# Expert-block numbers read ahead without a range check, and a new order of TensorE's last work, in a graph and mixture-of-experts kernel

**Profiler page.** How to read it: one execution, slowest core, us unless ns; L and a number is a source line. 1 busy time by engine, 2 the same in 40 slices (tenths; PEclk the granted TensorE clock), 3 DMA queues, 4 the chain that set the end, 5 groups by cost and what they waited for, 6 DMA issues and landing times.

```text
span 524.1 us, 7630 instructions
## 1 busy us (share of the span) xinstructions
PE 474.5 (91%) x2638; PEld 329.2 (63%) x2638; DVE 221.9 (42%) x561; ACT 166.0 (32%) x363; POOL 191.0 (36%) x201
## 2 busy tenths in 40 slices
PE   2798899989999997989999999999999999999492
PEld 2343457768565653856578778777777877657061
DVE  4789961312443547342120023320137775354126
ACT  2799672222211116321150042320345133121100
POOL 3103000191502601790516805051164196803072
PEclk9999999999999998999999999999999999999866
DMA  5999999969999779758108000300041049287875
GB/s 124 404 423 421 424 409 359 337 249 321 390 411 422 263 298 418 265 193 289 73 2 269 11 1 0 104 1 3 15 112 36 1 155 321 90 259 251 286 206 184
DMA packets 36598, 115.30 MB, mean 220 GB/s; under 512 B 6496, under 2 KB 6557, under 8 KB 28111
## 3 DMA queue, kind: packets, MB, share of 16 engines
q1 hardware_dynamic: 34318, 112.22, 59.0%
q0 software_dynamic: 2240, 2.57, 1.9%
HBM read 105.76 MB, written 9.01 MB: 219 GB/s over the span
## 4 chain that ended last, share of the span: by engine, by line
PE 80%; issue 6%; POOL 4%; DVE 4%; DMA 2%; ACT 2%; DVEq 1%; SPq 1%; POOLq 0%
PE ps L1500 16%; PE ps L1502 14%; PE ps L1501 14%; PE ps L1524 10%; PE ps L1859 9%; PE ps L1585 5%; PE ps L1975 2%; POOL got L749 2%; PE ps L1704 2%; PE ps L1947 2%; PE ps L1508 1%; DMA got<-y_dram,slot_u 1%; POOL piece_lo L677 1%; DMA y_dram<-ybuf 1%; PE ps L1762 1%
## 5 line engine op out<-in xcount | busy, mean ns | idle before, releaser
L1524 PE MATMUL ps<-ring,sel_att 128*32 128x512 f32 x512 | 66.9, 609 | 5.8 <-DMA ring<-in_L_gnn_basis_dram 2.2
L1500 PE MATMUL ps<-piece_hi,ht_hi 128*125 128x512 f32 x140 | 56.1, 401 | 0.8 <-PE ps L1502 0.6
L1501 PE MATMUL ps<-piece_lo,ht_hi 128*125 128x512 f32 x140 | 55.1, 394 | 0.0
L1502 PE MATMUL ps<-piece_hi,ht_lo 128*125 128x512 f32 x140 | 55.1, 394 | 0.0
L1007 DVE SCALAR_TENSOR_TENSOR u_lo<-ps,gates,u_hi 125x512 fp32r<-125x512 f32 x20 | 15.0, 751 | 94.1 <-ACT u_hi L1408 94.1
L676 POOL CAST piece_hi<-piece_raw 128x512 fp32r<-128x512 f32 x28 | 19.9, 709 | 92.9 <-issue 68.7
L677 POOL TENSOR_TENSOR piece_lo<-piece_raw,piece_hi 128x512 fp32r<-128x512 f32 x28 | 37.6, 1342 | 12.9 <-issue 10.7
L857 DVE TENSOR_SCALAR oh_n<-iota_n,keys 125x626 f16<-125x626 f16 x100 | 38.5, 385 | 8.1 <-PE ps L1585 6.1
L1859 PE MATMUL ps<-u_hi,cf 125*125 125x512 f32 x100 | 39.9, 399 | 1.3 <-PE ps L1502 1.3
L1859 PE MATMUL ps<-u_lo,cf 125*125 125x512 f32 x100 | 39.4, 394 | 0.0
L1585 PE MATMUL ps<-oh_n,oh_m 125*128 125x313 f16 x200 | 31.4, 314 | 4.4 <-DVE oh_m L858 4.4
(11 more groups left out here) (323 smaller groups left out, 969.9 us busy)
## 6 DMA issues: line engine op xcount, KB each, us to landing
ring<-in_L_gnn_basis_dram SPq DMA_DIRECT2D x64, 1024.0 KB, 9.3
w_home<-in_L_ffn_W_sp_dram SPq DMA_DIRECT2D x27, 256.0 KB, 3.9
w_home<-in_L_ffn_W_fq_dram SPq DMA_DIRECT2D x24, 256.0 KB, 3.1
rel_dram<-stag SPq DMA_DIRECT2D x16, 256.0 KB, 8.4
w_raw<-rel_dram SPq DMA_DIRECT2D x8, 512.0 KB, 6.7
piece_raw<-in_L_mix_Wkqv_dram SPq DMA_DIRECT2D x3, 1024.0 KB, 10.3
y_dram<-ybuf SPq DMA_DIRECT2D x12, 256.0 KB, 4.5
piece_raw<-in_L_mix_W_dram SPq DMA_DIRECT2D x2, 1024.0 KB, 10.3
```

The costliest lines, as they stand in the source:

```text
L1500: pe.matmul(target, a_hi, b_hi, start=first, stop=False, skip_group_check=skip)
L1501: pe.matmul(target, a_hi, b_lo, start=False, stop=False, skip_group_check=skip)
L1502: return pe.matmul(target, a_lo, b_hi, start=False, stop=last, skip_group_check=skip)
L1524: last = pe.matmul(ps[32 * c:32 * c + 32, rel_bank(ch), :], sel_att[:, ch // CHUNKS, g].rearrange("p r q -> p (r q)"), ring[slot][:, c * D ...
```

**Old kernel.**

| what | us |
|---|---|
| median of the timed runs | 525.56 |
| the profiled execution, its time / its span | 526.13 / 524.1 |
| mean granted TensorE clock, share of full | 0.974 |
| TensorE: last hidden tile ends / last sort product of the second bank ends | 480.2 / 485.2 |
| shared expert's first half: 6 products ahead of `sort_rows(1, 3)`, 6 behind it | 481.22 to 482.42, 483.18 to 484.36 |
| last block tile's products end | 501.4 |
| first gather starts / sixth (second bank's first) starts | 498.50 / 507.05 |
| first write of `out` is issued | 517.25 |

**Task.**

```python
def _bank_residual(x2, Wr, br, W1, b1, W2, b2):      # x2: [625, 512], E = 8, FF = 128
    probs = softmax(x2 @ Wr + br)
    expert = argmax(probs); gate = probs[expert]
    # every row goes to its expert:
    h = gelu(x2[row] @ W1[expert] + b1[expert])
    out = h @ W2[expert] + b2[expert]
    return out * gate
...
xn2 = layernorm(x)
shared = gelu(xn2 @ Ws1 + bs1) @ Ws2 + bs2
x = x + shared + _bank_residual(xn2, ..._sp) + _bank_residual(xn2, ..._fq)
```

**Change tried.** SyncE's reading of the block numbers becomes a function of its own (`load_numbers`), which leaves out the range check at run time. Those of tiles 4 to 12 are all read in one place, ahead of the load of tile 4, instead of each just ahead of its own load. The first bank's block tiles 5 and 6 move from behind hidden tiles 17 and 18 to the places just ahead of the second bank's fourth and fifth sort products, and the shared expert's first layer (first half), which stood there, goes behind all block tiles. ScalarE's and VectorE's copies and the order in which the PSUM banks are passed on follow.

```diff
-        for j in range(NY):
+        for j in range(NY - 2):
             TURN += [("h", 2 * NT + 2 + j), ("o", j)]
-        TURN += [("h", 4 * NT - 1), ("c", 1)] + [("o", j) for j in range(NY, 2 * NY)] + [("e", t) for t in range(NT)]
+        TURN += [("h", 4 * NT - 3), ("h", 4 * NT - 2), ("h", 4 * NT - 1), ("c", 1)] + [("o", j) for j in range(NY - 2, 2 * NY)] + [("e", t) for t in range(NT)]
...
+            expert_of = {}
+            def load_numbers(j):
+                b, i = divmod(j, NY)
+                at, count = b * NB + 4 * i, y_rows(j) // SB
+                _, expert_of[j] = nc.values_load_multi_w_load_instructions(
+                    block_ei[0:1, at:at + count], engines=[mybir.EngineType.SP], min_val=0, max_val=E - 1,
+                    skip_runtime_bounds_check_because="VectorE limits each number to 0 .. E - 1 where it makes it")
             def load_w2(j):
...
-                b, i = divmod(j, NY)
-                at, count = b * NB + 4 * i, y_rows(j) // SB
-                _, experts = nc.values_load_multi_w_load_instructions(
-                    block_ei[0:1, at:at + count], engines=[mybir.EngineType.SP], min_val=0, max_val=E - 1)
-                for c, expert in enumerate(experts):
-                    sp.dma_start(w2_home[HOME[j]][:, c, :], w2_of[b][bass.ds(expert, 1), :, :].rearrange("e f n -> f (e n)")
+                for c, expert in enumerate(expert_of[j]):
+                    sp.dma_start(w2_home[HOME[j]][:, c, :], w2_of[j // NY][bass.ds(expert, 1), :, :].rearrange("e f n -> f (e n)")
                                  ).then_inc(w2_in[HOME[j]], 16)
             for j in range(3):
+                load_numbers(j)
                 load_w2(j)
             for n in range(UNIT[1, 1, 4] + 1, len(UNITS) - 1):
                 load_unit(n)
-            load_w2(3)
-            load_w2(2 * NY - 1)
+            for j in (3, 2 * NY - 1):
+                load_numbers(j)
+                load_w2(j)
             load_unit(len(UNITS) - 1)
+            for j in range(4, 2 * NY - 1):
+                load_numbers(j)
             load_w2(4)
             load_w2(5)
             store_block(0)
...
@@ VectorE
-                if m in (2 * NT + 3, 2 * NT + 5, 2 * NT + 7):
+                if m in (2 * NT + 3, 2 * NT + 5):
                     take_block(m - 2 * NT - 2)
+            take_block(5)
             rest_of_rows(1, NT - 1)
@@ ScalarE
-            take_block(6)
             gated_rows(1, 3)
             gated_rows(1, 4)
+            take_block(6)
             take_sorted(1)
...
-            shared_row(0)
             for j in range(8, 2 * NY, 2):
                 take_block(j)
+            shared_row(0)
             shared_row(1)
@@ TensorE
-                if 0 <= j < NY:
+                if 0 <= j < NY - 2:
                     block_tile(j)
-            shared(0, 0, 2)
+            block_tile(5)
             sort_rows(1, 3)
-            shared(0, 2, KT)
+            block_tile(6)
             sort_rows(1, 4)
             for j in range(NY, 2 * NY):
                 block_tile(j)
+            shared(0, 0, KT)
             shared(1, 0, KT)
```

**Predicted.** TensorE was to bound the kernel until the last sort product at 485.2 us, then SyncE's program. With the readings moved, the first gather starts some 8.5 us sooner: 8.5 us off, 517.0 us, range 513.5 to 521.5.

**Effect.** Faster: a run takes 1.4% less time than it did.

| | before | after |
|---|---|---|
| median of the timed runs, us | 526.92 | 519.43 |
| lowest to highest, us | 525.28 to 528.78 | 518.45 to 520.59 |
| span of the profiled execution, us | 524.1 | 516.5 |
| mean granted TensorE clock | 0.974 | 0.990 |

The ratio of after to before is 0.9858, with a 95% interval of 0.9811 to 0.9904: 7.5 us off, by the interval 5 to 10. Every ratio in this document is over runs in the fast state alone, and in the experiments it is not the quotient of the two medians beside it, which lies within 0.004 of it and inside the same interval.

The account below looks back on a forecast made before the run.

Parts of the forecast that it names:

- its rival: Rival for SyncE's half alone: a good part comes from TensorE's new order, this half gives 4 to 5 us; no chance given.
- When SyncE takes over: End of the kernel before: TensorE bounds until the last sort product ends at 485.2 us, SyncE's program from there on.
- The readings fit into SyncE's wait: Ahead of load 4: nine unchecked readings, estimated 1 us each, fit about into SyncE's 8.4 us wait for TensorE.
- the danger that the prediction named: Nine readings at 2.9 us take 26 us, load 4 goes out at 469, time about 531 us; slower by over 1%: 0.04.
- TensorE's last sort product two us sooner: TensorE: last hidden tile ends 2 us sooner, at 478.2; the sort ends near 483 instead of 485.2 us.
- The store: First bank's last store: goes out at 485, lands at about 490, so the first gather starts some 8.5 us sooner.
- The second bank's tiles: They end near 489 us, stores land by 496; the second bank's gathers follow at once, the last issued by 505.2.
- The last term: End of the kernel: the second bank's last gather has landed by 511 us instead of 519.1.

**Why the prediction was right, and where its sum was off.**

The forecast was 517.0 us, 8.5 us off, from moving the reading of block numbers out of SyncE's late program; measured were 519.43 us, 7.5 us off (ratio 0.9858, 0.9811 to 0.9904).

**The main cause.** Before, the end of the kernel hung on SyncE. It spent 5 us for each block tile late in the kernel: 1.9 us to issue four weight loads, 0.4 us for a store, and 2.7 to 2.9 us to read and check four block numbers. The first bank's last store stood at the end of that program and went out 8 us after TensorE's last sort product; the first bank's five gathers waited for it, and the second bank's five stand behind these. With SyncE's half of the change alone, engines in the old order, the kernel took 519.05 us against 527.40 (ratio 0.9813, 0.9768 to 0.9858; the medians alone divide to 0.984), the whole gain. With the new order of the engines alone it took 527.20 against 527.40 (ratio 0.9997, 0.9962 to 1.0032), nothing that can be measured. These two runs tell the cause from its rival.

**It isn't TensorE's clock.** The mean granted clock of the profiled run rose from 0.974 to 0.990 of full speed, about as much as the time fell. But at the same mean clock of 0.978 a run of the kernel before took 526.98 us, and one with SyncE's half of the change alone 518.77.

**When SyncE takes over: earlier than forecast.** The prediction had TensorE bound the kernel until the last sort product at 485.2 us, and SyncE only from there. Between 466 and 494 us SyncE's waits in the trace before come to 1.4 us in all (us in total, times, longest us):

```profile
SPq L574 <- PE ps L1975: 1.0, 1, 1.0
SPq L559 <- DVE ybuf L1158: 0.4, 1, 0.4
```

So SyncE ran at its own pace for some 20 us before that product. This fits the run with the new order alone: the product came 2.0 us sooner from the first bank's block tile 0 on, and the time stayed.

**The readings fit into SyncE's wait: right.** Nine readings, at an estimated 1 us each for which the prediction named no row, were to fit into an 8.4 us wait; they took 6.7 us, and the load behind them waited for TensorE all the same.

**Checks or place: either is nearly enough.** The prediction didn't part the two. Unchecked but each just ahead of its load, the kernel took 521.01 us (ratio 0.9844, 0.9795 to 0.9894). Checked but ahead, it took 522.00 (0.9865, 0.9817 to 0.9913). Both had the engines' new order, which alone had 72.2 us from the first bank's block tile 0 to the end; they had 68.4 and 67.0, and the full change 66.8. The two don't add up, because each already brings SyncE nearly level with TensorE. The second run also settles the danger that the prediction named, that nine readings at full price would push the weight load for block tile 4 behind its use and cost 5 us: even with the checks they took 16 us where 26 were feared, and that load went out 7 us ahead of its use. Most of the difference is that a register load of four numbers took 0.86 us there and not the 1.65 us of the late one.

**TensorE's last sort product two us sooner: right, and worth next to nothing.** It ended 2.0 us sooner from block tile 0 on (32.4 against 34.4), as forecast. But the second bank's results are wanted by GpSimd only once the first bank's five gathers are through. With the readings moved, the old order had the end of the stretch at 66.2 us and the new one at 66.8. The new order moves block tiles 5 and 6, and with them the first bank's last store, 5.5 us later (from 29.0 to 34.4), and it takes GpSimd's wait for the second bank's last store from 6.11 to 0.36 us. One cancels the other. A difference of 0.6 us between two traces is not one that these runs can show.

**What was off: terms of the sum.** The store was taken to land in 4.84 us, as before; the one that counts took 6.06. While it was under way the DMA engines moved 387 GB/s, against 339 during the 4.84 us before, and the weight loads of block tiles 11 and 12 had gone out 2.5 us apart, against 5.3. That they compete is likely and was not tried. The second bank's tiles were to end near 489 us and their stores to land by 496. They ended at 491.7, after TensorE had waited 2.54 us for the weights of block tile 12, and GpSimd could go on only at 498.72. Hardly anything was lost by that, as its first five gathers had just ended (a wait of 0.36 us). The last term is the end. The forecast itself had the last rows landed at 511 instead of 519.1 us, which is 8.1 us, and summed 8.5. They landed at about 510.9, an estimate from the median landing time, but that no longer ends the kernel. The first bank's rows land at 502.6, and VectorE then adds them, the products and the second bank's rows in three rounds of 3.1 us each, one behind the other; the last of these additions starts at 511.37. The prediction named no such round. Before, VectorE was nearly as late as the last gather: its last addition followed the landing at 519.10, and without that wait it could have started about 0.1 us sooner (an estimate from the same 3.1 us for a round).

From the start of block tile 0 on the stretch became 6.6 us shorter and not 8.5. The other 1.0 us between the two profiled spans (7.6 us) lies ahead of that tile, where TensorE's instructions are the same. There the clock fell once in the kernel before, to a mean of 0.83 from 200 to 210 us, after TensorE had been busy for 1.5 of the 3 us from 203 on; in the kernel after it stayed at 1.00. So that part isn't a gain of the change, and it is luck that it brings the difference of the two spans nearer to the forecast.

The Trainium skill, "DMA: Bandwidth & Descriptors", section "Issuing engines are not separate DMA queues", calls the sequencer's time to initiate a DMA "usually small relative to the DMA itself". For one DMA the trace before agrees: a weight load kept SyncE for 0.5 us, against a median of 3.1 us from issue to landing. What held the end was the sum on one engine, four loads, a store and a reading, 5 us for each tile.

**What to carry to other kernels.**

An engine that does no arithmetic can set the end: look at the gap between its DMA issues, multiply it by how many stand ahead of the one that everything waits for, and look since when that engine has not waited for anyone. Register loads and their range checks count there; put them where that engine waits anyway, or leave out checks for numbers that are limited where they are made, and expect, where one of the two already brings that engine level with the others, little more from the second. Before moving work of the bottleneck engine, ask whether the consumer behind it is free: here two us sooner at the sort met a queue of gathers.

**What the runs showed of the hardware that was not expected.**

SyncE's load of three or four numbers from SBUF into registers has no fixed price. In the kernel before it took 293 to 1653 ns (duration ns min/median/max, first and last start us, for all and for three stretches):

```profile
L574 SPq TENSOR_LOAD <-block_ei x14: 293/740/1653, 422.4 to 488.5; - x14
...
L574 SPq TENSOR_LOAD <-block_ei x3: 297/304/503, 422.4 to 429.7; - x3
...
L574 SPq TENSOR_LOAD <-block_ei x4: 812/1152/1637, 459.8 to 473.4; - x4
...
L574 SPq TENSOR_LOAD <-block_ei x1: 1653/1653/1653, 488.5 to 488.5; - x1
```

A DMA issued just before doesn't decide it: the two of 297 and 304 ns stood behind four weight loads each. All five from 1426 ns up stood behind a store, but in the kernel with unchecked readings in place one behind a store took 873 ns. Nine of them in a row, with a DMA share of 0.13, took 0.86 us each for the most part, after the first two of 0.30. What makes the price was not tried. The Trainium skill, "DMA: Bandwidth & Descriptors", section "Latency and other measured facts", gives about 600 ns as the floor of a `tensor_load`; here the least was 293 ns, and the measurement decides.

A range check cost about 0.25 us for each number (147 ns of register arithmetic, 18 ns of assertion and the gaps between), 1 us for four. And each weight load at an address from a register kept SyncE for 0.5 us (1.88 us for four), so that even without any reading a tile's load and store hold it for 2.3 us.

TensorE paid twice for late weights in the kernel before: it waited, and then ran slower. In the trace before it waited 2.78 and 4.35 us for the weights of block tiles 11 and 12, and from 494 to 502 us its granted clock was 0.50, the lower level of 1.2 GHz. The last tile's six products, before and after:

```profile
499.45 1.93 PE L1975 MATMUL ps<-w_last,sorted_h 128*32 128x512 f32 x6
```

```profile
490.69 1.03 PE L1986 MATMUL ps<-w_last,sorted_h 128*32 128x512 f32 x6
```

VectorE's last addition could have started only about 0.1 us sooner (the estimate above), so this slower stretch hardly moved the end.
